# Preparations shared with GpSimd, and scores issued one unit ahead in the first attention

## What was changed

In `prepare`, GpSimd normalises chunks 1 and 3 of each round and VectorE chunks 0 and 2. Where there is a `keep`, the normalised tiles are written into it by either engine and transposed from there; the copy is gone. The two rounds are written out instead of looped. In the first attention alone (`lead=1`), TensorE issues the scores of unit s+1 at step s, across the border of two sequences too, so it waits for the next sequence's operand rows at step 15 of the one before.

```diff
+    def normalise(eng, i, j):
+        for t in range(TPC):
+            ins = eng.tensor_scalar(normalised(i, j, t), m.x[:, ds((FLIGHT * i + j) * TPC + t, 1), :].rearrange("p t d -> p (t d)"),
+                                    mv[:, j, t, 0:1], rstd[:, j, t:t + 1], ALU.subtract, ALU.mult)
+        return ins
...
-            with dve.Fori(0, CHUNKS // FLIGHT) as i:
-                link = Link(dve, chain, i, 2 * FLIGHT)
+            for i in range(CHUNKS // FLIGHT):
+                link = Link(dve, chain, i, FLIGHT + FLIGHT // 2)
...
+                    if by_gpsimd(j):
+
+                        dve.wait_ge(used[j], i + 1)
+                        dve.sem_inc(fence, 1)
...
                     dve.wait_ge(std_ready[j], i + 1)
+                    if by_gpsimd(j):
+                        dve.reciprocal(rstd[:, j, :], std[:, j, :]).then_inc(rstd_ready[j], 1)
+                        continue
                     link(dve.reciprocal(rstd[:, j, :], std[:, j, :]))
 
                     dve.wait_ge(tr_ready[j], i + 1)
-                    if keep is not None:
-                        dve.wait_ge(kept[j], i + 1)
-                    for t in range(TPC):
-                        ins = dve.tensor_scalar(xn[:, j, t, :], m.x[:, ds((FLIGHT * i + j) * TPC + t, 1), :],
-                                                mv[:, j, t, 0:1], rstd[:, j, t:t + 1], ALU.subtract, ALU.mult)
-                    ins.then_inc(xn_ready[j], 1)
+                    normalise(dve, i, j).then_inc(xn_ready[j], 1)
...
-                        ins = pe.transpose(m.bank[j][:, t * P:(t + 1) * P], xn[:, j, t, :], m.ident[:, :])
+                        ins = pe.transpose(m.bank[j][:, t * P:(t + 1) * P], normalised(i, j, t), m.ident[:, :])
...
+            for i in range(CHUNKS // FLIGHT):
                 for j in range(FLIGHT):
-                    pool.sem_inc(kept[j], 1)
-                with pool.Fori(0, CHUNKS // FLIGHT) as i:
-                    for j in range(FLIGHT):
+                    if by_gpsimd(j):
+                        pool.wait_ge(rstd_ready[j], i + 1)
+                        pool.sem_inc(pool_fence, 1)
+                        pool.wait_ge(tr_ready[j], i + 1)
+                        pool.sem_inc(pool_fence, 1)
+                        ins = normalise(pool, i, j)
+                        ins.then_inc(xn_ready[j], 1)
                         pool.wait_ge(xn_ready[j], i + 1)
-                        pool.tensor_copy(keep[:, ds((FLIGHT * i + j) * TPC, TPC), :], xn[:, j, :, :]).then_inc(kept[j], 1)
+                        pool.sem_inc(used[j], 1)
...
-            for loaded in self.rows_loaded:
-                pe.wait_ge(loaded, 2 * 16 * (b + 1))
+            if first:
+                rows_ready(b)
+                for u in range(self.lead):
+                    scores(b, j, u)
+            elif not self.lead:
+                rows_ready(b)
             for step in self.steps(last):
-                if step < UNITS:
-                    scores(b, j, step)
+                if step + self.lead < UNITS:
+                    scores(b, j, step + self.lead)
+                elif step < UNITS and not last:
+                    if step + self.lead == UNITS:
+                        rows_ready(b + 1)
+                    scores(b + 1, 1 - j, step + self.lead - UNITS)
...
-    A = Attention(nc, m, "a0", weights_ready, 3, v_taken=3)
+    A = Attention(nc, m, "a0", weights_ready, 3, v_taken=3, lead=1)
```

More of the change, by code:

```diff
@@ L132, in prepare, with by_gpsimd, normalised @@
     out_ready = [m.stage_sem(f"{name}_out{j}") for j in range(FLIGHT)]
-    kept = [m.stage_sem(f"{name}_kept{j}") for j in range(FLIGHT)]
+    rstd_ready = [m.stage_sem(f"{name}_rstd{j}") for j in range(FLIGHT)]
+    used = [m.stage_sem(f"{name}_used{j}") for j in range(FLIGHT)]
     eps_set = m.stage_sem(f"{name}_eps")
-    chain, fence = m.stage_sem(f"{name}_chain"), m.stage_sem(f"{name}_fence")
+    chain, fence, pool_fence = (m.stage_sem(f"{name}_{n}") for n in ("chain", "fence", "pool_fence"))
+    def by_gpsimd(j):
+        return j % 2 == 1
+    def normalised(i, j, t):
+        if keep is not None:
+            return keep[:, ds((FLIGHT * i + j) * TPC + t, 1), :].rearrange("p t d -> p (t d)")
+        return xn[:, j, t, :]
+    def normalise(eng, i, j):
[3 more added lines that the diff above has]
+        return ins
     with nc.Block() as block:
@@ L169, in _ @@
             act.wait_ge(eps_set, 1)
-            with act.Fori(0, CHUNKS // FLIGHT) as i:
+            for i in range(CHUNKS // FLIGHT):
                 for j in range(FLIGHT):
@@ L182, in _ @@
                 pe.sem_inc(tr_ready[j], 1)
-            with pe.Fori(0, CHUNKS // FLIGHT) as i:
+            for i in range(CHUNKS // FLIGHT):
                 for j in range(FLIGHT):
@@ L195, in _ @@
                 load(sp)
-        if keep is not None:
-            @block.gpsimd
-            def _(pool):
-                for j in range(FLIGHT):
-                    pool.sem_inc(kept[j], 1)
-                with pool.Fori(0, CHUNKS // FLIGHT) as i:
-                    for j in range(FLIGHT):
+        @block.gpsimd
+        def _(pool):
+            for j in range(FLIGHT):
+                pool.sem_inc(used[j], 1)
+            for i in range(CHUNKS // FLIGHT):
+                for j in range(FLIGHT):
+                    if by_gpsimd(j):
[5 more added lines that the diff above has]
+                        ins.then_inc(xn_ready[j], 1)
                         pool.wait_ge(xn_ready[j], i + 1)
-                        pool.tensor_copy(keep[:, ds((FLIGHT * i + j) * TPC, TPC), :], xn[:, j, :, :]).then_inc(kept[j], 1)
+                        pool.sem_inc(used[j], 1)
 S_RING, P_RING, T_RING = 2, 4, 4
@@ L243, with __init__ @@
     RAW_AT, SPLIT_AT, ROWS_AT, LOAD_AT, PREPARE_AT = 1, 3, 7, 9, 9
-    def __init__(self, nc, m, name, weights_ready, raw, v_taken=2, pad=0):
+    def __init__(self, nc, m, name, weights_ready, raw, v_taken=2, pad=0, lead=0):
         self.nc, self.m, self.name, self.pad = nc, m, name, pad
         self.weights_ready = weights_ready
-        self.raw, self.v_taken = raw, v_taken
+        self.raw, self.v_taken, self.lead = raw, v_taken, lead
         self.proj_steps = raw
@@ L416, in scores, with rows_ready @@
             ins.then_inc(self.sc_full, 1)
+        def rows_ready(b):
+            for loaded in self.rows_loaded:
+                pe.wait_ge(loaded, 2 * 16 * (b + 1))
         def transposes(b, u):
```

## The program it belongs to

```python
def _layernorm(x, axis=-1, eps=1e-05):
    m = jnp.mean(x, axis=axis, keepdims=True)
    v = jnp.var(x, axis=axis, keepdims=True)
    return (x - m) / jnp.sqrt(v + eps)

# first attention; 16 heads of 8
    q = x @ Wq
    k = x @ Wk
    v = x @ Wv
    latent_kv = (k + v) @ W_down_kv
    k_rec = latent_kv @ W_up_k
    v_rec = latent_kv @ W_up_v
    qh, kh, vh = (heads(q), heads(k_rec), heads(v_rec))
    scores = jnp.einsum('bhqd,bhkd->bhqk', qh, kh) * scale
    scores = jnp.clip(jnp.nan_to_num(scores, nan=-1000000000.0), -CLAMP, CLAMP)
    scores = scores * decay[None, None, :, :]
    attn = jax.nn.softmax(scores, axis=-1)
    out = jnp.einsum('bhqk,bhkd->bhqd', attn, vh)
    return (out.transpose(0, 2, 1, 3).reshape(B, S, D_MODEL) @ Wo, latent_kv)

    x = x + _L0_attn_ref(_layernorm(x, axis=-1), ...)
    x = x + _L0_ffn_ref(_layernorm(x, axis=-1), ...)
    # and so on: eight blocks, eight normalisations
```

## Baseline

| what | value |
| --- | --- |
| median of the timed runs | 3547.79 us |
| the profiled execution, its time and its span | 3567.13 us, 3565.3 us |
| busy, share of the span: TensorE, VectorE, ScalarE, GpSimd | 77%, 67%, 51%, 31% |
| granted TensorE clock, mean of the span | 0.659 |
| first preparation | 11.87 to 34.4 us |
| first attention, first scores to last addition to x | 57.4 to 688.5 us |
| TensorE and VectorE busy in 300 to 400 us | 89.02 and 86.61 us, clock 0.52 |
| normalising and turning: L160 (VectorE) x256, L189 (TensorE) x256 | median 340 ns, 421 ns |

### One profiled run, no edit

One profiled execution on the slowest core, in us unless ns is written; L12 is line 12 of the kernel. 1 busy time (PEld: TensorE's weight loads), 2 busy tenths in 40 slices (PEclk: granted clock), 3 DMA queues, 4 the chain that ended last, 5 costly groups with the idle time before them and its releaser, 6 DMA issues. The chain is left out here.

```text
span 3565.3 us, 70512 instructions
## 1 busy us (share of the span) xinstructions
PE 2737.2 (77%) x17730; PEld 1978.2 (55%) x17730; DVE 2380.0 (67%) x8156; ACT 1817.9 (51%) x4276; POOL 1096.7 (31%) x1397
## 2 busy tenths in 40 slices
PE   4888888643766739999999578849688888889585
PEld 2555555432355626666666467734465566557585
DVE  5888888845454448888888722343588888888523
ACT  3666666503321138777777334423577777763121
POOL 2222222102115431111110271631555445520535
PEclk9965555555678955555555599969555555559698
DMA  3112211095006722111111177826455555546365
GB/s 84 37 35 44 44 35 35 18 421 247 0 31 179 196 60 46 36 36 36 36 36 36 64 212 196 226 75 273 109 137 134 134 132 135 127 113 101 119 185 154
DMA packets 499678, 388.29 MB, mean 109 GB/s; under 512 B 168150, under 2 KB 452412, under 8 KB 497492
## 3 DMA queue, kind: packets, MB, share of 16 engines
q1 hardware_dynamic: 485076, 356.11, 36.4%
q0 software_dynamic: 14336, 29.39, 2.8%
HBM read 183.70 MB, written 201.65 MB: 108 GB/s over the span
## 5 line engine op out<-in xcount | busy, mean ns | idle before, releaser
L552 ACT ACTIVATE scratch<-scratch 128x256 f32<-128x256 f32 x1536 | 695.9, 500 | 511.4 <-POOL scratch L736 223.5
L424 PE MATMUL bank<-ident,scratch 128*128 128x128 f32 x3072 | 829.3, 423 | 101.3 <-DVE scratch L620 84.7
L424 PEld LDWEIGHTS bank<-ident,scratch 128*128 128x128 f32 x3072 | 536.8, 212 | 414.3 <-ACT scratch L552 207.2
L620 DVE SCALAR_TENSOR_TENSOR scratch<-bank,scratch 128x512 f16<-128x512 f32 x768 | 524.2, 683 | 36.9 <-ACT scratch L560 23.9
L413 PE MATMUL bank<-keep 48*128 48x256 bf16 x1536 | 452.0, 396 | 65.8 <-issue 52.4
L443 PEld LDWEIGHTS bank<-scratch 128*128 128x128 f16 x6144 | 332.3, 113 | 111.9 <-DVE scratch L626 57.4
L560 ACT ACTIVATE scratch<-bank 128x512 f16<-128x512 f32 x512 | 297.9, 582 | 83.1 <-PE bank L424 68.4
L443 PE MATMUL bank<-scratch 128*128 128x27 bf16 (+1 forms) x6144 | 309.2, 186 | 40.2 <-DVE scratch L626 36.4
L2131 POOL DMA_INDIRECT scratch<-answers,scratch x224 | 211.9, 946 | 264.6 <-DMA answers<-scratch 176.0
L336 POOL CAST scratch<-scratch 128x512 bf16<-128x512 f32 x192 | 102.4, 534 | 579.6 <-ACT scratch L885 486.6
L909 ACT ACTIVATE scratch<-w_iota,scratch 128x256 f32<-128x256 f32 x512 | 275.2, 589 | 1.6 <-DVE scratch L937 1.6
(11 more groups left out here) (270 smaller groups left out, 4273.2 us busy)
## 6 DMA issues: line engine op xcount, KB each, us to landing
numerators<-scratch SPq DMA_DIRECT2D x256, 168.0 KB, 3.0
keep<-operand_rows SPq DMA_DIRECT2D x192, 192.0 KB, 4.3
arena<-in_experts SPq DMA_DIRECT2D x142, 256.0 KB
arena<-in_experts SPq DMA_DIRECT2D x107, 322.0 KB
relative_keys<-scratch SPq DMA_DIRECT2D x32, 832.0 KB, 3.5
dispatched<-arena SPq DMA_DIRECT2D x5, 5120.0 KB, 39.0
answers<-arena SPq DMA_DIRECT2D x5, 5120.0 KB, 100.1
operand_rows<-scratch SPq DMA_DIRECT2D x96, 192.0 KB, 2.1
```

Of the source, the lines that this page charges most:

```text
L424: ins = pe.transpose(self.b_tr[u % 2][:, (e * QT + kt) * P:(e * QT + kt + 1) * P], self.p[:, u % P_RING, e, self.pad + kt * P:self.pad + ( ...
L552: ins = act.activation(self.p[:, u % P_RING, e, self.numbers], self.s[:, u % S_RING, e, :], ACT.Exp, bias=self.ext[:, u % S_RING, e:e + 1] ...
L620: dve.scalar_tensor_tensor(self.pT[:, slot, 1, :], self.b_tr[u % 2][:, :], NUMERATOR_SCALE, self.pT[:, slot, 0, :], ALU.mult, ALU.subtract ...
```

## Expected

VectorE was taken to set the pace, gapless in the first attention except for waits, and normalising in the preparations. 3547.8 - 40 (scores ahead) - 20 (eight preparations) gave about 3488 us, 8 in 10 between 3466 and 3516.

## Timing with the edit

About level: a run takes 0.31% more time than it did.

The changed kernel took 3558.76 us, the median of 20 runs (3549.18 to 3569.55), beside 3547.74 us for the kernel before, also of 20 (3537.83 to 3559.75): a ratio of 1.0031, 95% interval 1.0020 to 1.0043. It is slower by 11 us. The profiled execution took 3555.51 us, span 3553.7 us. The kernel before had a profiled execution 19 us above its own median, so the two spans can't be set against each other. Stage times here are differences of starts and ends in the timelines.

The account below looks back on a forecast made before the run.

Parts of the forecast that it names:

- The size of GpSimd's chunk: Preparations: GpSimd normalises a chunk of four 128x128 operations in an estimated 1.2 to 1.6 us, against VectorE's 1.1 to 1.4.
- The path inside a preparation: Eight preparations: first round about 2.2 us shorter, second ends some 0.7 us earlier, ScalarE's table load takes some back; 2.5 us each.
- The copies into the kept tile: Preparations: copies lay beside the path, worth nothing by themselves, except that they slowed VectorE's normalisations; no size given.
- Scores one unit ahead: First attention: issuing scores one unit earlier, ahead of the transposes, hides TensorE's bursts; 40 of 54 us of waits come back.
- The way to a slower kernel: First attention: waiting for the latest clamp delays turned numerators 0.3 us in 256 units, adding 77 us; about 3571 us; slower 0.02.

## Afterwards

### Why the prediction was wrong

The forecast was 3488 us, 60 us faster; the kernel is 11 us slower. The main cause is GpSimd: it takes 3.2 us for a chunk (four tiles of 128 tokens) that VectorE normalises in 1.1 to 1.4 us. The eight preparations grew from 191.8 to 209.1 us, 17.3 us more; with all chunks back on VectorE and the rest of the change kept, they took 177.1 us, and the whole kernel was 0.6% faster than the kernel before, not 0.3% slower. The second cause is a stall that the written-out rounds brought into another stage: with the new preparations VectorE stood still for 4 us at each of six turns of the loop of the first attention, which took back most of what issuing scores ahead had won.

**The size of GpSimd's chunk: wrong, and the step that turned the sign.** The prediction took 1.2 to 1.6 us for four tiles, between a 128x512 copy (0.6 us) and a two-input operation on 128x512 (1.2 us). It measured 3.2 us: 0.8 us a tile for subtract and multiply with two values per partition, against 0.34 us on VectorE. The estimate was also added up short: 0.6 to 1.2 us and four starts of 0.2 us make 1.4 to 2.0 us, still well under 3.2. A copy and a two-input operation were not rows of this operation, and nothing in the trace before bounded it from above. The Trainium skill, "GPSIMD Engine Reference", section 4.1 "Engine selection", calls one-input operations there roughly line-rate; this case doesn't agree for this one, 792 ns against 342 ns by the medians, 2.3 times as long.

**The path inside a preparation: the shape was right, the gain was not.** A preparation runs in two rounds of four chunks. The prediction had VectorE free earlier in the first round, and ScalarE close to the new path. With 3.2 us chunks, two of them in line on GpSimd, the last chunk of a round was turned and stored so late that ScalarE's square roots for the second round came late too, and VectorE waited 1.45 us for them. The forecast 2.5 us less a preparation became 3.4 to 3.8 us more where nothing is kept and 1.1 to 1.5 us more where the tile is kept.

**The copies into the kept tile: named rightly, but left without a term in the sum.** In five preparations GpSimd copied each normalised chunk, and the prediction said that this cost nothing by itself but slowed VectorE. So it was: VectorE's mean for a tile was 416 ns beside the copies and 341 ns in place, with GpSimd empty, 2.4 us over the 32 tiles. That is most of the 2.5 to 2.8 us by which a preparation with a kept tile is shorter when all chunks stay on VectorE (24.8 to 25.0 us before, 22.0 to 22.4 us then). Five times 2.4 us, an estimate of 12 us, was there to be won with no chunk on GpSimd.

**Scores one unit ahead: the mechanism was right, the size too large.** VectorE's waits for scores in the first attention were 54 us, and the prediction took 40 of them. With the old preparations and the scores ahead alone, the kernel took 3527.85 us beside 3553.71, 26 us less, and the first attention 611.1 us instead of 631.1, 20 us less; where the other 6 us lie was not looked into. The waits for scores fell to 8.5 us, but 20 us came up elsewhere, as TensorE's projections now delayed transposes and value products. The prediction had said that not all could come back because TensorE was busy 89 of 100 us; it took too little off for it.

**A stage that the forecast left out: what the written-out rounds do to the loop behind them.** With the new preparations alone and the scores in their old order the first attention grew to 653.9 us, with gaps of 4 us on VectorE at its loop's turns. In the kernel before, writing out VectorE's two rounds and nothing else brought gaps of 3 us and made it 654.4 us, and the whole kernel 0.33% slower; in the changed kernel, looping them again removed the gaps. Wherever the gaps were, 40 to 42 transfers of instructions ran in that stage, and 10 or 11 where they weren't. They also meet in time: in each of the 24 gaps of the four kernels that have them, a transfer starts 0.8 to 1.1 us after VectorE's last instruction, and between 180 and 620 us the three kernels without gaps have no such transfer at all. By the Trainium skill, "Runtime: NRT & Kernel Launch", section "Instruction fetch mechanics", a taken branch to code outside the two pages that an engine holds has to fetch it first and stalls. The trace agrees: 29 transfers more, and gaps that end on nothing but issue. That the fetches cause the gaps rests on their meeting in time and on their coming and going together in seven kernels. Whether the length of VectorE's program matters or where its loop begins in it was not separated.

The sum: 17.3 us for the preparations, -20.0 for the scores ahead and +15.1 for what the new preparations did to the first attention (626.2 less 611.1) is +12.4 us, beside 11.0 measured. Part of that agreement is luck. The gaps alone are +22.2 us, by the intervals at the borders of sequences; 6.5 us came back in the first six steps of the sequences, which take 13.3 us where TensorE's granted clock rose to 1.0 (2.4 GHz) for a few us in them and 15.8 us where it stayed at 0.50. It rose in 7 sequences in full in the changed kernel, in 4 with the old preparations and the scores ahead, in 11 with all chunks on VectorE and in 2 with looped rounds. No run shows what decides it, and each count is of one execution. In the other kernels the two stages do not always give the size, nor even the sign: with VectorE's rounds written out in the kernel before they add up to +22 us where +9 to +12 was measured, with all chunks on VectorE to -35 where -24 was measured, and for the changed kernel with looped rounds to +7 where the kernel came out 9 us faster. The rest lies in later stages, which also moved (the second attention, 663 us before, was between 649 and 662 us in the others), and was not followed up.

**The way to a slower kernel** that was named was later turned numerators, 0.3 us a unit, with 3571 us; its sum took off all 54 us of waits for scores, where the forecast took 40. What came up of such waits was about 20 us, less than the scores gave back. It was GpSimd, named there only in passing, that made the kernel slower, and not by contention.

### What to carry to other kernels

Before work goes to another engine, find a row of that very operation there, with its kind of operands; a copy of the same bytes is no bound (0.6 us for 128x512 against 3.2 us here). Two halves split evenly over two engines end with the slower one: at 3.2 us against 1.4 us a chunk, two of four are too many. And where a kernel has long loops further on, look at the instruction queue and at gaps marked "issue" after any edit that changes an engine's program ahead of them, since an unchanged stage grew by 23 us here, 15 of them at the turns of its loop. Before a stage's time is compared between two single executions, look at the granted clock in both: here it was worth 2.4 us a sequence, and 6 to 12 us of the differences between kernels.

### What the runs showed of the hardware

- Writing out one engine's rounds in eight short stages, with the same work, made VectorE stand still for 3 us at each of six turns of a loop behind it, and for 4 us in the changed kernel. Gaps of this sort were also in the kernel before, in its second attention (four of 2.8 us) and its third (three of 3.9 us).
- GpSimd's operation with two values per partition took 0.79 us on 128x128 with VectorE idle as well as busy, where GpSimd needs 1.16 us for a two-input operation on four times as many elements.
- A copy of GpSimd (128x512, 0.61 us) that started beside VectorE's normalisation made that one take 0.75 to 0.78 us instead of 0.34 us, until the copy ended; the three behind it were back at 0.33 us. GpSimd's own normalisations did not do this: 31 of VectorE's that lay wholly inside one of them took 342 ns.
- The projections and the steps around them took 13.3 us where the granted clock rose from 0.50 to 1.0 for 3 to 10 us in them, and 15.8 us at 0.50 throughout.
